# Eight scatter issues of one chunk, moved to the first eight steps of the scan's last chunk

## The chip, the cores and the metric

One Trainium2 chip, one of its cores, one launch. The metric is the device time of that core in microseconds (us), the median of several executions. The core has five engines with queues of their own: TensorE (PE) multiplies matrices, VectorE (DVE) and ScalarE (ACT) work elementwise, GpSimd (POOL) works elementwise and issues the indirect DMAs, SyncE (SP) issues the other DMAs. Each engine runs its instructions in the order of the program and waits on semaphores that other engines or finished DMAs raise.

## What is computed

One layer of a small language model on 32 x 128 = 4096 tokens of width 256. Cut to what matters:

```python
h = level_emb[levels(x)] * 0.15               # 32 possible rows
h = h + attn(layernorm(h))                    # in/out projections around a scan:
    # h_t = exp(A*dt_t) * h_{t-1} + dt_t*B_t*x_t ;  y_t = sum(h_t * C_t)
h = h + ffn(layernorm(h))                     # mixture of experts, 8 experts, top 2
    # each token goes to 2 of 8 experts (capacity 1280), 256 -> 1024 -> gelu -> 256,
    # weighted by its gate and summed
```

## The kernel before, in words

**Scan part.** The tokens are worked on in 8 chunks of 512 (c = 0 to 7), each in 16 steps (g_ or g = 0 to 15; the other engines count half steps, q = 0 to 31). In a step TensorE expands three operands into PSUM out of tables: the decay (`abank`, L1650), the decay times C (`cbank`, L1651) and the input (`bank` or `misc`, L1689 and L1690). ScalarE copies the first two to SBUF (L863 `decay_a`, L874 `copy_ca`), VectorE runs the scan (L1221). GpSimd then makes the even tokens' part (L718 `mul_even`; in steps 4, 9 and 14 VectorE does this, L1227) and multiplies the odd part by C (L742 `mul_odd`). TensorE sums the states of two steps at a time (L1708 `sum_states`), two to three steps behind the scan. The buffer that `copy_ca` writes has four slots, so the copy of a step waits for the even product of four steps before.

**What lies behind a chunk.** After chunk c come, spread over the steps of the two chunks that follow, the output projection (L1721), two normalisations, the router's logits, the choice of two experts and the place of each token in its expert's region (the last of these is L1395, which raises `route_done`). GpSimd then scatters the chunk's rows (input in two halves, gates, token number) into `dispatch_rows` in DRAM: `send` (L748), eight indirect DMAs, for 4 tiles of 128 tokens and 2 experts each. The rows lie in one of two buffers (`payload` and, in the trace, `weights`, which is the name of the array that holds the second one), and each buffer has its own semaphore, `scattered[0]` for even chunks and `scattered[1]` for odd ones. The sends of chunk c are issued while chunk c + 3 is scanned, one after every second step (g_ = 1, 3, ... 15).

**Expert part.** It works on tiles of 256 rows of one expert. The first eight tiles (`E_TILES`) are taken only from the rows of chunks 0 to 4 (`E_CHUNK` = 4), so they can start when the scan is over, while the last chunks are still being normalised and routed. For a tile SyncE loads its rows (L573 `load_x`, with the row number read at L572), TensorE turns them (L1767 `turn_rows`), ScalarE takes the gate and copies them (L924 after a table load of its own, L928, `take_x`), TensorE multiplies (L1789 to L1791 `first_product`, into `bank`), ScalarE applies gelu (L934, L938), VectorE splits (L1501), TensorE multiplies again (L1813 to L1815 `second_product`), VectorE weights (L1520) and GpSimd adds to the output in DRAM (L764). The first loads stand in SyncE's order right behind the last scan chunk:

```python
def first_loads():
    for k in range(2):
        sp_.wait_ge(scattered[k], 16 * 2 * TILES * ((E_CHUNK + 2 - k) // 2))
    sp_.wait_ge(tiles_early, 1)
    sp_.wait_ge(a_ready, a_at["A", NG - 1, 0] + 1)
    sp_.wait_ge(b_ready, b_at["B", NG - 1, 0] + 1)
    for i in range(FR):
        load_x(i, i, True)
```

`scattered[0]` must count the 24 sends of chunks 0, 2 and 4, `scattered[1]` the 16 of chunks 1 and 3; `tiles_early` is VectorE's list of the first eight tiles; the last two say that TensorE has expanded the last step. The first `turn_rows` on TensorE and the first `take_x` on ScalarE also wait for the last scan (`scan_done`). In TensorE's order the last two state sums and the output projection of chunk 7 stand behind the first tile's `first_product`.

Of the kernel before, what the change touches and what calls it, by code (L numbers as in the profile page):

```python
# [60 lines left out]
def program(nc, x_tok, level_emb, w_inT, b_in, w_dtT, b_dt, a_log, w_BT, b_B, w_CT, b_C, d_skip,  # L61
# [5 lines left out]
    with ctx:  # L67
# [238 lines left out]
        E_TILES, E_CHUNK = 8, 4  # L306
# [313 lines left out]
        def _(pool):  # L620
# [73 lines left out]
            def input_own(k):  # L694
                pool.wait_ge(p_dtx, 1)
                wait(pool, q_bval, k)
                g.tensor_tensor(b_own.rearrange(grid, n=STATE),
                                tmps[3][0:COMBOS, k * DQ:(k + 1) * DQ].unsqueeze(2).to_broadcast([COMBOS, DQ, STATE]),
                                dbc[0:COMBOS, HID:HID + STATE].unsqueeze(1).to_broadcast([COMBOS, DQ, STATE]),
                                ALU.mult).then_inc(q_own, 1)  # L700
# [13 lines left out]
            def mul_even(c, g_):  # L714
                n_ = PG * c + g_
                pool.wait_ge(scan_done, n_ + 1)
                pool.wait_ge(ca_copied, n_ + 1)
                g.tensor_tensor(segs(even_part(n_))[:, :, 1:], segs(odd_part(n_))[:, :, 0:SEQ // 2 - 1],  # L718
                                segs(caslot(n_))[:, :, 1:], ALU.mult).then_inc(even_p, 1)

            def clear_later_slots():

                pool.wait_ge(ac_ready, QUARTERS)
                pool.wait_ge(b_table_ready, QUARTERS)
                pool.wait_ge(onehot_ready, 8)
                for k in range(RING0, RING):
                    g.memset(segs(ring[k][:, 0:CHUNK])[:, :, 0:1], 0.0)
                for k in range(ARING0, ARING):
                    g.memset(segs(a_slots[k])[:, :, 0:1], 0.0)
                pool.drain().then_inc(slots_clear, 1)  # L730

            def mul_odd(c, g_):
                n_ = PG * c + g_
                pool.wait_ge(scan_done, n_ + 1)
                if g_ == 0:
                    pool.wait_ge(a_copied, a_at["C", c, 0] + 1)
                if g_ in VEC_EVEN:
                    pool.wait_ge(even_v, evens(VEC_EVEN, n_) + 1)
                else:
                    pool.wait_ge(even_p, evens(POOL_EVEN, n_) + 1)  # L740
                pair = odd_part(n_).rearrange("p (q k) -> p q k", q=2)
                g.tensor_tensor(pair, pair, c_sb[c % 2].unsqueeze(1).to_broadcast([P, 2, PAIRS]), ALU.mult).then_inc(odd_p, 1)  # L742

            def send(cp, j, k):
                if j == 0 and k == 0:
                    pool.wait_ge(route_done, cp + 1)
                    pool.wait_ge(rows_init, 16 * (2 * INIT_PARTS + 1))
                g.indirect_dma_start(  # L748
                    out=rows_dram, out_offset=bass.IndirectOffsetOnAxis(slot_i[cp % 2][:, j, k:k + 1], 0),
                    in_=payload[cp % 2][:, j, :], in_offset=None, bounds_check=last_row,  # L750
                    oob_is_err=False).then_inc(scattered[cp % 2], 16)

            def step(m, u):
                i, s, _ = ahead(m, u, 0)
                pool.wait_ge(f_ys, i + 1)
                pool.wait_ge(f_meta, i + 1)

                if not isinstance(i, int) or i > 0:
                    pool.wait_ge(f_out, sums_sent)
                pool.reg_add(sums_sent, sums_sent, 32)  # L760

                pool.wait_ge(h_stored, 16 * (E_CHUNK + 1 if isinstance(i, int) and i < E_TILES else NCHUNK))
                for k in range(2):
                    g.indirect_dma_start(  # L764
                        out=out, out_offset=bass.IndirectOffsetOnAxis(tok_i[s][:, k:k + 1], 0),
                        in_=y_sb[s][:, k, :], in_offset=None, compute_op=ALU.add,
                        bounds_check=last_sum, oob_is_err=True).then_inc(f_out, 16)
# [3 lines left out]
            def body(c, main, prev, prev2):  # L771

                pairs = [(j, k) for j in range(TILES) for k in range(TOPK)]
                for g_ in range(PG):
                    if main:
                        if c == 0 and g_ == PG - 1:
                            clear_later_slots()
                        if g_ in POOL_EVEN:
                            mul_even(c, g_)
                        mul_odd(c, g_)  # L780
                        if c == 0 and g_ in (3, 7):
                            input_own(g_ // QG + 2)
                    if c >= 3 and g_ % 2 == 1:
                        send(c - 3, *pairs.pop(0))
                if c == NCHUNK + 1:
                    for i in range(BEGUN):
                        step(0, i)

            chunks(body)
            pool.wait_ge(tiles_ready, 1)  # L790
            tile_steps(pool, (step, 0, BEGUN))
# [1132 lines left out]
```

## Time and profile before

| | |
|---|---|
| time, median of 3 runs | 929.38 us (928.35 to 933.91) |
| time of the profiled execution | 927.28 us |
| its span | 925.5 us, 17820 instructions |
| mean granted TensorE clock | 0.831 of full speed |
| PE / DVE / ACT / POOL busy | 76% / 64% / 51% / 54% |
| HBM | 81 GB/s over the span |

The span runs from the first instruction of the profiled execution to the last; the other 1.8 us of its time lie around it. Busy shares are means over stages with different limits: the preparation, the scan up to 504 us, and the expert part behind it. A row of a timeline gives the start, the duration, engine, line, operation and operands, and in brackets how long the engine was idle before and what ended that.

### The profile page before, as it was taken

How to read it: one execution, taken by the hardware profiler on the slowest of the kernel's cores; microseconds unless marked ns; L12 is line 12 of the kernel's file. 1: busy time of each engine (PE TensorE's matmuls, PEld its weight loads, DVE VectorE, ACT ScalarE, POOL GpSimd, SP SyncE). 2: the span in 40 equal slices, each digit the busy share in tenths (PEclk: the TensorE clock that was granted, in tenths of full speed). 3: DMA queues.
4: the chain of work that ended last, by engine and by line, in shares of the span. 5: the costliest groups of instructions: out<-in, count | busy, mean ns of one | idle time of the engine just before them, and what ended most of it. 6: DMA issues, size and time to landing. Idle time of an engine off the chain costs nothing.

```text
span 925.5 us, 17820 instructions
## 1 busy us (share of the span) xinstructions
PE 704.2 (76%) x5348; PEld 454.6 (49%) x5349; DVE 589.0 (64%) x1148; ACT 472.1 (51%) x791; POOL 497.9 (54%) x426
## 2 busy tenths in 40 slices
PE   2144568686877768586693677889999999999992
PEld 1011123231322324133241555768888888888882
DVE  6897878778697896979888164565543333333330
ACT  3243346654546564554742628357755555555550
POOL 3376678865878879698777205352222223322222
PEclk8555669786867877787777799989999999999997
DMA  6999801101121121211201204345633332333222
GB/s 209 272 267 272 211 12 47 46 12 46 42 74 42 36 76 47 64 42 35 63 15 39 78 23 114 89 126 143 160 66 59 48 48 46 51 49 50 46 23 23
DMA packets 63984, 74.30 MB, mean 80 GB/s; under 512 B 5895, under 2 KB 57646, under 8 KB 63664
## 3 DMA queue, kind: packets, MB, share of 16 engines
q1 hardware_dynamic: 51632, 57.90, 22.7%
q0 software_dynamic: 12288, 15.58, 10.1%
q8 instruction: 36, 0.59, 0.3%
q14 instruction: 28, 0.23, 0.1%
HBM read 31.44 MB, written 43.52 MB: 81 GB/s over the span
## 4 chain that ended last, share of the span: by engine, by line
PE 57%; DVE 21%; ACT 8%; issue 8%; DMA 2%; POOL 1%; SPq 1%; POOLq 0%; ACTq 0%; DVEq 0%
PE bank L1789 6%; PE bank L1791 6%; PE ybank L1708 6%; PE bank L1790 6%; DVE weights L1221 6%; PE pre L1721 4%; PE pre L1814 3%; PE pre L1813 3%; PE pre L1815 3%; PE ybank L1813 3%; PE ybank L1814 3%; PE ybank L1815 3%; PE bank L1650 2%; ACT arena L863 2%; PE bank L1689 1%
## 5 line engine op out<-in xcount | busy, mean ns | idle before, releaser
L764 POOL DMA_INDIRECT out<-arena x64 | 102.7, 1605 | 227.3 <-DVE arena L1520 205.6
L742 POOL TENSOR_TENSOR weights<-weights,arena 128x512 f32<-128x512 f32 x128 | 182.7, 1429 | 45.3 <-DVE weights L1227 27.5
L1789 PE MATMUL bank<-arena,weights 128*128 128x256 f16 x512 | 142.2, 278 | 15.0 <-issue 7.4
L934 ACT ACTIVATE arena<-bank 128x512 f32<-128x512 f32 x128 | 76.4, 597 | 133.2 <-PE bank L1791 128.2
L1501 DVE SCALAR_TENSOR_TENSOR arena<-arena 128x512 f16<-128x512 f32 x128 | 87.5, 691 | 85.5 <-ACT arena L938 85.3
L1790 PE MATMUL bank<-arena,weights 128*128 128x256 f16 x512 | 141.4, 276 | 0.0
L1791 PE MATMUL bank<-arena,weights 128*128 128x256 f16 x512 | 141.2, 276 | 0.0
L863 ACT ACTIVATE arena<-bank 128x504 f32<-128x504 f32 x100 | 59.4, 594 | 104.5 <-PE bank L1650 101.4
L1221 DVE TENSOR_TENSOR_SCAN weights<-arena,bank 128x512 f32<-128x512 f32 x58 | 70.2, 1211 | 57.4 <-issue 31.6
L1650 PE MATMUL bank<-arena 64*128 64x256 f16 x256 | 59.6, 321 | 52.7 <-ACT arena L863 15.4
L718 POOL TENSOR_TENSOR weights<-weights,arena 128x504 f32<-128x504 f32 x55 | 70.8, 1286 | 51.0 <-DVE weights L1221 49.3
L1708 PE MATMUL ybank<-weights,sel 128*32 128x512 f32 x512 | 98.2, 852 | 0.0
L938 ACT ACTIVATE arena<-arena 128x512 f16<-128x512 f32 x128 | 80.6, 630 | 5.0
L1813 PE MATMUL ybank<-weights,arena 128*128 x256 | 70.5, 275 | 0.0
L1815 PE MATMUL ybank<-weights,arena 128*128 x256 | 70.4, 275 | 0.0
L1814 PE MATMUL ybank<-weights,arena 128*128 x256 | 70.3, 275 | 0.0
L1813 PE MATMUL pre<-weights,arena 128*128 x256 | 69.8, 273 | 0.0
L1814 PE MATMUL pre<-weights,arena 128*128 x256 | 69.8, 273 | 0.0
L1815 PE MATMUL pre<-weights,arena 128*128 x256 | 69.8, 273 | 0.0
L1689 PE MATMUL misc<-arena 96*128 96x256 f16 x128 | 39.9, 328 | 32.2 <-DVE weights L1221 32.1
L718 POOL TENSOR_TENSOR weights<-weights 128x504 f32<-128x504 f32 x49 | 57.6, 1176 | 10.3 <-DVE weights L1221 9.9
L1789 PEld LDWEIGHTS bank<-arena,weights 128*128 x512 | 50.3, 98 | 24.3 <-issue 16.8
(284 smaller groups left out, 1598.5 us busy)
## 6 DMA issues: line engine op xcount, KB each, us to landing
dispatch_rows<-weights SPq DMA_DIRECT2D x18, 1192.5 KB, 18.1
arena<-in_w SPq DMA_DIRECT2D x64, 256.0 KB, 2.9
arena<-dispatch_rows SPq DMA_DIRECT2D x33, 265.0 KB, 2.9
out<-rows SPq DMA_DIRECT2D x8, 512.0 KB, 3.2
weights<-in_a_log SPq DMA_DIRECT2D x1, 2048.0 KB, 11.7
weights<-level_scratch SPq DMA_DIRECT2D x1, 1024.0 KB, 5.5
out<-arena POOLq DMA_INDIRECT x64, 3.8
weights<-in_w_inT SPq DMA_DIRECT2D x2, 256.0 KB, 3.0
```

Source lines behind the costliest of these rows:

```text
L718: g.tensor_tensor(segs(even_part(n_))[:, :, 1:], segs(odd_part(n_))[:, :, 0:SEQ // 2 - 1], segs(caslot(n_))[:, :, 1:], ALU.mult).then_inc( ...
L742: g.tensor_tensor(pair, pair, c_sb[c % 2].unsqueeze(1).to_broadcast([P, 2, PAIRS]), ALU.mult).then_inc(odd_p, 1)
L764: g.indirect_dma_start(out=out, out_offset=bass.IndirectOffsetOnAxis(tok_i[s][:, k:k + 1], 0), in_=y_sb[s][:, k, :], in_offset=None, compu ...
L1221: v.tensor_tensor_scan(odd_part(n_), aslot(n_), item_bank("B", n_, 0)[:, :], 0.0, ALU.mult, ALU.add).then_inc(scan_done, 1)
L1501: v.scalar_tensor_tensor(h_lo[s][:, 2 * b:2 * b + 2, :], g_sb[b].rearrange(pair, j=2), H_UP, h_hi[s][:, 2 * b:2 * b + 2, :], ALU.mult, ALU ...
L1708: last = mm(ybank[32 * m:32 * m + 32, :], sel[:, blk, :], both_parts(g0 + m // 2, m % 2), start=False, stop=(blk == 3))
L1789: mm(o, wh, x_T[s][:, 0, c, :], start=(c == 0), stop=False)
L1790: mm(o, wh, x_T[s][:, 1, c, :], start=False, stop=False)
L1791: last = mm(o, wl, x_T[s][:, 0, c, :], start=False, stop=(c == 1))
L1813: mm(o, hh, wh, start=(j == 0), stop=False)
L1814: mm(o, hh, wl, start=False, stop=False)
L1815: last = mm(o, hl, wh, start=False, stop=(j == 7))
```

## The change

The eight sends of chunk 4, which are issued while chunk 7 (the last scan chunk) is worked on, stand behind each of the steps 0 to 7 instead of behind the steps 1, 3, 5, ... 15. Those of all other chunks stay where they are.

```diff
--- before.py
+++ after.py
@@ -780,7 +780,10 @@
                         mul_odd(c, g_)
                         if c == 0 and g_ in (3, 7):
                             input_own(g_ // QG + 2)
-                    if c >= 3 and g_ % 2 == 1:
+                    if c == E_CHUNK + 3:
+                        if pairs:
+                            send(c - 3, *pairs.pop(0))
+                    elif c >= 3 and g_ % 2 == 1:
                         send(c - 3, *pairs.pop(0))
                 if c == NCHUNK + 1:
                     for i in range(BEGUN):
```

GpSimd's order at the start of chunk 7, before the change. The first two rows are step 0; `L748` with `payload` and `slot_i` is a send of chunk 4.

```order
L718 TENSOR_TENSOR weights<-weights,arena 128x8x63 [waits ca_copied,scan_done]
L742 TENSOR_TENSOR weights<-weights,arena 128x512 [waits even_p,a_copied,scan_done]
L718 TENSOR_TENSOR weights<-weights,arena 128x8x63 [waits ca_copied,scan_done]
L742 TENSOR_TENSOR weights<-weights,arena 128x512 [waits even_p,scan_done]
L748 DMA dispatch_rows<-payload,slot_i 20736x265 [waits rows_init,route_done]
L718 TENSOR_TENSOR weights<-weights 128x8x63 [waits ca_copied,scan_done]
L742 TENSOR_TENSOR weights<-weights,arena 128x512 [waits even_p,scan_done]
L718 TENSOR_TENSOR weights<-weights 128x8x63 [waits ca_copied,scan_done]
L742 TENSOR_TENSOR weights<-weights,arena 128x512 [waits even_p,scan_done]
L748 DMA dispatch_rows<-payload,slot_i 20736x265
```

The same place after the change:

```order
L718 TENSOR_TENSOR weights<-weights,arena 128x8x63 [waits ca_copied,scan_done]
L742 TENSOR_TENSOR weights<-weights,arena 128x512 [waits even_p,a_copied,scan_done]
L748 DMA dispatch_rows<-payload,slot_i 20736x265 [waits rows_init,route_done]
L718 TENSOR_TENSOR weights<-weights,arena 128x8x63 [waits ca_copied,scan_done]
L742 TENSOR_TENSOR weights<-weights,arena 128x512 [waits even_p,scan_done]
L748 DMA dispatch_rows<-payload,slot_i 20736x265
L718 TENSOR_TENSOR weights<-weights 128x8x63 [waits ca_copied,scan_done]
L742 TENSOR_TENSOR weights<-weights,arena 128x512 [waits even_p,scan_done]
L748 DMA dispatch_rows<-payload,slot_i 20736x265
```

The send with the wait for `route_done` has moved from behind step 1 to behind step 0, and each further step up to step 7 has a send behind it. In GpSimd's whole order nothing is added or taken away.

SyncE's order at the first load, which is the same before and after the change:

```order
L565 DMA out<-rows 128x4x256 [waits h_ready]
L572 TENSOR_LOAD tile_row [waits a_ready,tiles_early,b_ready,scattered1,scattered0]
L572 ISA x2
L573 ISA
L573 DMA arena<-dispatch_rows 128x2x265
```

All five waits of `first_loads` stand on the instruction that reads the first row number.

## Rows read from the trace of the kernel before

**Rows 1.** The page, busy time by engine: us, share of the span, instructions.

```profile
PE 704.2 (76%) x5348; PEld 454.6 (49%) x5349; DVE 589.0 (64%) x1148; ACT 472.1 (51%) x791; POOL 497.9 (54%) x426
```

**Rows 2.** Busy time by stretch: length, busy us of five engines, PEclk, DMA share, GB/s.

```profile
500.00:504.00 4.00, 0.77 (x8) 0.00 (x0) 3.90 (x14) 1.84 (x3) 2.16 (x3) 0.99 0.02 6
504.00:517.00 13.00, 1.03 (x9) 0.80 (x10) 1.55 (x5) 2.56 (x4) 10.27 (x11) 0.50 0.38 113
...
520.00:522.00 2.00, 2.00 (x16) 1.59 (x15) 0.00 (x0) 1.25 (x3) 0.00 (x0) 0.76 0.08 27
...
534.00:536.00 2.00, 0.00 (x0) 0.00 (x0) 0.26 (x1) 2.00 (x3) 0.00 (x0) 1.00 0.00 0
606.00:880.00 274.00, 274.00 (x2589) 244.36 (x2588) 113.91 (x231) 163.74 (x274) 82.00 (x52) 0.99 0.39 74
```

**Rows 3.** Chain that ended last, 504 to 518 us: start us, us, what.

```profile
506.47 2.86 DMA dispatch_rows<-payload,slot_i
...
509.34 0.47 SPq L572
...
510.32 3.13 DMA arena<-dispatch_rows
...
514.41 1.28 ACT L924
...
516.98 0.39 PE bank L1789
```

**Rows 4.** Waits of SyncE's queue, 445 to 520 us: total us, times, longest.

```profile
SPq L572 <- DMA dispatch_rows<-payload,slot_i: 9.5, 1, 9.5
SPq L580 <- PE bank L1650: 3.7, 1, 3.7
...
SPq L581 <- PE misc L1690: 1.6, 1, 1.6
```

**Rows 5.** Timeline of SyncE, 493 to 525 us: start us, us, instruction.

```profile
494.05 0.38 SPq L565 DMA_DIRECT2D out<-rows  x1
```

**Rows 6.** Timeline of VectorE, end of the scan: start us, us, instruction.

```profile
502.53 1.21 DVE L1221 TENSOR_TENSOR_SCAN weights<-weights,misc 128x512 f32<-128x512 f32 x1
```

**Rows 7.** Timeline of TensorE, 480 to 516 us; idle time before in brackets.

```profile
486.30 1.07 PE L1708 MATMUL ybank<-weights,sel 128*32 128x512 f32 x8
...
513.59 1.01 PE L1767 MATMUL misc<-ident,arena 128*128 128x128 f16 x8 [12.82 <-DMA arena<-dispatch_rows]
```

**Rows 8.** Timeline of GpSimd, 440 to 600 us; idle time before in brackets.

```profile
472.87 1.08 POOL L718 TENSOR_TENSOR weights<-weights 128x504 f32<-128x504 f32 x1 [0.55 <-DVE weights L1221]
...
476.28 1.09 POOL L718 TENSOR_TENSOR weights<-weights 128x504 f32<-128x504 f32 x1 [0.92 <-DVE weights L1221]
477.51 1.27 POOL L742 TENSOR_TENSOR weights<-weights,arena 128x512 f32<-128x512 f32 x1
478.93 0.99 POOL L748 DMA_INDIRECT dispatch_rows<-payload,slot_i  x1 [0.16 <-issue]
479.94 1.10 POOL L718 TENSOR_TENSOR weights<-weights,arena 128x504 f32<-128x504 f32 x1
...
484.48 1.27 POOL L742 TENSOR_TENSOR weights<-weights,arena 128x512 f32<-128x512 f32 x1 [2.02 <-DVE weights L1227]
...
488.17 1.27 POOL L742 TENSOR_TENSOR weights<-weights,arena 128x512 f32<-128x512 f32 x1
489.40 1.09 POOL L718 TENSOR_TENSOR weights<-weights 128x504 f32<-128x504 f32 x1
...
558.23 0.98 POOL L748 DMA_INDIRECT dispatch_rows<-payload,slot_i  x1 [40.49 <-DVE slot_i L1395]
```

**Rows 9.** Timeline of ScalarE, 480 to 520 us.

```profile
486.88 0.59 ACT L874 ACTIVATE arena<-bank 128x512 f32<-128x512 f32 x1
```

**Rows 10.** Waits of TensorE, 517 to 620 us: total us, times, longest.

```profile
PE bank L1738 <- ACT weights L891: 7.2, 2, 4.2
PE bank L1789 <- ACT arena L934: 4.9, 1, 4.9
```

## The prediction, made before the changed kernel ran

> **What bounds the kernel now.** I read the page first, then the busy time by stretch, then the chain that ended last between the two parts of the program. The page says that TensorE is the busiest engine, with 76% of the span [rows 1]. By stretch this splits: from 606 to 880 us TensorE is busy in every microsecond, at a granted clock of 0.99, while between 504 and 517 us it works for 1.03 of 13 us, at 0.50 [rows 2]. The first stretch can't be shortened by issuing anything earlier; the second one is a hole. The chain [rows 3] says what fills it: the last send of chunk 4 is issued at 506.47 and lands after 2.86; SyncE reads the row number and has the first load out at 510.32; that lands after 3.13, near 513.45; ScalarE reads the expert's number, loads a table (514.41, 1.28), copies the turned rows, and the first product starts at 516.98. TensorE shows the same from its side: 12.82 us idle ahead of L1767, ended by the load of `dispatch_rows` [rows 7].
>
> So the last send is the late one, as long as nothing else in the list of SyncE's waits comes as late. The waits of SyncE's queue give them in order [rows 4]: 3.7 us for the last decay expansion (L580), 1.6 us for the last input expansion (L581), then 9.5 us for the scatter. They begin when the store of 494.05 is issued, after 0.38 [rows 5]: 494.43 + 3.7 + 1.6 = 499.7, and 499.7 + 9.5 = 509.2, which meets the 509.34 of the chain. Without the scatter wait SyncE goes on at 499.7.
>
> **What the change removes: the term that counts.** The eight sends are the same; the last of them moves from behind step 15 to behind step 7. Before, step 7's products are done at 478.78 (477.51 + 1.27) and the next send goes out at 478.93 [rows 8]; even with the delay worked out below the last send of chunk 4 is issued near 482 and lands near 485, some 15 us before SyncE asks. The first load then goes out at 499.7 + 0.98 (509.34 to 510.32 in the chain [rows 3], which is the work of reading the row number) = 500.7 and lands, after the same 3.13, at 503.8. Behind it stands one wait more, which is met today: the last scan ends at 502.53 + 1.21 = 503.74 [rows 6], and ScalarE and TensorE both want it. So both conditions are met at about 503.8, the load by a tenth later. From there the path is the one of today: 516.98 − 513.45 = 3.5 us to the first product, now at 507.3. The shift is 513.45 − 503.8 = **9.65 us**. If the load took 1 us less, nothing more would come of it, since the scan ends at 503.74; if it took 4.1, the gain would be 8.7.
>
> **What it adds: four sends earlier in GpSimd's queue.** Of the eight places steps 1, 3, 5 and 7 have their send already, so the sends behind steps 0, 2, 4 and 6 are new and those behind 9, 11, 13 and 15 are gone. A send costs its queue what the rows show: L742 at 477.51, send at 478.93, next product at 479.94 is 2.43 us from product to product; without a send it is 488.17 to 489.40, 1.23 us [rows 8]. One send pushes what is behind it by 1.2 us. The lag over today's times grows by that at steps 0, 2, 4: 3.6 us ahead of step 6. Then GpSimd's idle times eat some of it [rows 8]: 0.55 ahead of 472.87 leaves 3.05, the send of step 6 makes it 4.25, 0.92 ahead of 476.28 leaves 3.3 for steps 7 and 8, 2.02 ahead of 484.48 leaves 1.3, and the send that is gone behind step 9 takes back 1.2. From step 10 on, GpSimd is where it is today, and later its pace is set by the scan, with free time where sends stood.
>
> Who waits for the late products? Two. TensorE sums steps 6 and 7 at 486.30 [rows 7]; step 7's product would be done at 478.78 + 3.3 = 482.1, 4.2 us ahead of that. ScalarE's copy of step 12 (486.88 [rows 9]) needs the even product of step 8, today 479.94 + 1.10, then 484.4: 2.5 us ahead. The other sums and copies that need steps 0 to 9 have more than that. So I cost the new sends at nothing on the path. The cover is the lead of 2.5 us; every microsecond of lag above it would hold `copy_ca`, and with it the scan.
>
> The price of a send is the term that the rows don't fix, since none of them was issued at just these times. From below: 0.98, beside an idle VectorE (558.23 [rows 8]). From above: doubled, 2.4 per send; four of them and less idle time to absorb give a lag near 8 us at step 8, so 5 to 6 us over the lead, of which the scan would lose as much at most. I take 1.2, the row of this chunk itself; the eight of before are in the same chunk beside the same busy VectorE.
>
> By the Trainium skill ("SBUF — State Buffer", section "Who interferes with whom") GpSimd and VectorE share a port pair, and a VectorE instruction in a two-port mode that is running keeps GpSimd from writing descriptors until it ends. The send at 478.93 beside a VectorE that is almost fully busy takes 0.99 against 0.98 beside an idle one [rows 8], so the trace shows next to none of it. By that rule a moved send could be held once, for the length of a VectorE instruction.
>
> **The clock.** From 500 to 504 TensorE is granted 0.99 and works for only 0.77; from 504 on 0.50. Over 520 to 522 the mean is 0.76, so it rises near 521, and the first product, from 516.98 on, runs about 4 us at 1.2 instead of 2.4 GHz, which costs about 2 us [rows 2, 3]. After the change TensorE has nothing from 500.77 (513.59 − 12.82 [rows 7]) to 503.8, then the transposes, 2.4 us of nothing, then the first product. I take it that the clock falls as today and rises as late as today: no term. If it didn't fall, the start would gain 2 us more; the 2 us of 534 to 536, idle throughout, were at 1.00 [rows 2]. That is one case below. The Trainium skill ("TensorE: Matmul & The Clock Gate", section "What's actually happening") has the array at half rate after idle time and at full rate after sustained work; the fall at 504 agrees with that, and by that rule the sum stays as it is.
>
> **Where the shift goes.** Behind 517 us every wait on TensorE hangs on work that starts from this tile or stands behind it in an engine's order: 4.9 us for the gelu of a tile, 7.2 us in two waits for ScalarE's copies of turned rows [rows 10]. None of them hangs on a time that stays put. The sends of chunk 5 go out 1.3 us earlier than today, behind step 15. Then 606 to 880 is solid TensorE work [rows 2], which moves as a block. I count the whole shift to the end.
>
> **Sum.** 927.28 − 9.65 = 917.6 us for the profiled execution. It was 2.1 us below the median of 929.38, so against the runs: 929.38 − 9.65 = **919.7 us**, 1.04% less. About 1% is what a measurement of this kernel can tell from no change, so this lies on that edge.
>
> **The rivals.**
> 1. *The clock pays or costs more.* Moving everything by 9.65 us moves the later light stretches too. With no fall at 504: 917.7. With one fall more, or one rise later, 2 to 3 us: 922.5. For it: the level changes several times between 504 and 610; against it: nothing says which way.
> 2. *The scan chunk gives back part.* GpSimd's products of steps 0 to 8 run up to 4.25 us later than today beside a VectorE that is nearly always busy from 478 to 504; if their collisions hold the last scan by 2 to 5 us, that is lost one for one: 922 to 925. Against it: from step 10 on all times are today's.
> 3. *Slower.* The place is `copy_ca` of step 12, with its lead of 2.5 us. For the sum to turn, the scan would have to end 9.65 us later, so the lag at step 8 would have to be 2.5 + 9.65 = 12 us, with four sends at over 3.5 us each in place of 1.2. Just past that: 931. No send in this trace is near it.
> 4. *It does nothing, or the gain is absorbed.* Were another condition of SyncE as late as the scatter (the early list, the expansions), the time would stay at 929. The waits [rows 4] speak against it; absorption behind 517 us would give 925 to 929, and the solid stretch speaks against that.
>
> **How the numbers follow.** The forecast as worked out, 918.5 to 921: 0.50. Rival 1: 0.15 for the gain (917 to 918.5), 0.12 for the cost (921 to 923). Rival 2: 0.12. Rival 3: 0.04. Rival 4: 0.07. The bounds of the load's landing (up to 1 us less) and the clock's cases give 917 to 923 as the likeliest case's own range. For 8 in 10 I go from 915.5 (the kept clock's 917.7, less the 1.0 us by which the lowest run of before lies under the median, less 1 for a second stretch that keeps its clock) to 925, the end of rival 2. Over 1% faster means below 920.1: a little over half of the forecast, most of what gains by the clock and of little else: 0.53. Within 1%: 0.42. Slower by over 1%: 0.05.
>
> **What would show it.** Right, if in the new profile the last send of `payload` is issued near 482, SyncE's wait for the scatter is gone, the first load is out near 500.7, L1767 starts near 503.9, the first product near 507.4, and the stretch of solid TensorE work begins near 596. The last scan should still end near 503.7, and L874 of step 12 near 486.9. Wrong, if the last scan ends over 2 us later (rival 2), if the load goes out late after some other wait (rival 4), or if the first product is early and 606 isn't (a gain absorbed). The granted clock by stretch decides rival 1.

## The result, and the profile after

The changed kernel takes **919.89 us** (median of 7, 919.03 to 922.19) against 928.35 us for the one before in the same comparison (median of 7, 926.58 to 934.57): a ratio of 0.9911, with an interval of 0.989 to 0.9932. By the ratio that is 8.3 us less (6.3 to 10.2); the two medians lie 8.5 us apart. The forecast was 9.65 us less and 919.7 us, reckoned from a median of 929.38 us for the kernel before. The profiled execution took 919.34 us.

The page of the changed kernel begins:

```profile
span 917.6 us, 17820 instructions
PE 702.3 (77%) x5348; PEld 453.6 (49%) x5349; DVE 589.1 (64%) x1148; ACT 472.0 (51%) x791; POOL 498.2 (54%) x426
```

The span is 7.9 us shorter with the same instructions, and every engine is busy for as long as in [rows 1], TensorE within 2 us. So the time came out of idle time. The new lines add three to the numbers of lines behind the change: L1789 is now L1792, L1221 is L1224, L1650 is L1653, L924 is L927, L1767 is L1770.

The chain that ended last, where [rows 3] had the scatter:

```profile
499.87 0.40 PE bank L1669
...
500.91 0.46 SPq L572
...
501.88 2.88 DMA arena<-dispatch_rows
...
505.71 1.28 ACT L927
...
507.21 0.92 ACT arena L931
...
508.28 0.39 PE bank L1792
```

No scatter is in it. SyncE goes on when TensorE has expanded the last step, reads the row number at 500.91, has the load out at 501.88, and the first product starts at 508.28 instead of 516.98. The waits of SyncE's queue from 440 to 515 us, against [rows 4]:

```profile
SPq L580 <- PE bank L1653: 4.4, 1, 4.4
...
SPq L581 <- PE misc L1693: 1.6, 1, 1.6
```

The 9.5 us for the scatter are gone, and none of the waits of the list has taken their place: what is left are the two for the expansions. TensorE and VectorE at the end of the scan, against [rows 6, 7]:

```profile
504.89 0.61 PE L1770 MATMUL misc<-ident,arena 128*128 128x128 f16 x8 [3.09 <-DMA arena<-dispatch_rows]
508.28 0.39 PE L1792 MATMUL bank<-arena,weights 128*128 128x256 f16 x1 [2.78 <-ACT arena L931]
```

```profile
502.85 1.21 DVE L1224 TENSOR_TENSOR_SCAN weights<-weights,misc 128x512 f32<-128x512 f32 x1
```

TensorE's hole ahead of the first transposes has shrunk from 12.82 us to 3.09. The last scan ends at 504.06. The busy time by stretch, against [rows 2]:

```profile
504.00:508.00 4.00, 0.61 (x8) 0.46 (x8) 1.83 (x7) 2.28 (x3) 3.47 (x4) 0.73 0.54 150
508.00:510.00 2.00, 1.72 (x9) 1.21 (x10) 0.00 (x0) 1.40 (x2) 1.62 (x2) 0.50 0.22 38
...
512.00:514.00 2.00, 2.00 (x17) 1.64 (x16) 0.00 (x0) 1.05 (x3) 1.70 (x2) 0.83 0.27 96
514.00:516.00 2.00, 2.00 (x23) 1.79 (x22) 0.00 (x0) 1.86 (x4) 1.39 (x3) 1.00 0.19 68
...
596.00:872.00 276.00, 274.44 (x2590) 244.46 (x2591) 115.75 (x234) 163.79 (x274) 83.56 (x53) 0.99 0.38 74
```

The granted clock (the last column but two) still falls to the half level behind the scan and rises after some 4 us of first products. TensorE's last long hole ends at 597.50 instead of 605.70 (6.67 and 6.61 us idle ahead of the same instruction); from there on it is busy throughout, 8.2 us earlier than before.

**One scale for all kernels.** To compare the traces I cut each at four places. A is the start of the first scan of the last chunk. The chunk is the time from there to the start of its last scan. B is the time from A to the first product. C is the time from the first product to the store of the last chunk's rows, and D what is left of the span. All in us:

| kernel | A | chunk | B | C | D | median (range, executions) |
|---|---|---|---|---|---|---|
| before | 452.2 | 50.3 | 64.8 | 35.9 | 372.6 | 928.35 (926.58 to 934.57, 7) |
| before, second | 453.4 | 49.0 | 63.3 | 38.4 | 372.4 | 929.21 (one) |
| before, third | 454.6 | 50.3 | 64.8 | 35.9 | 372.7 | 929.62 (one) |
| changed | 450.7 | 52.1 | 57.5 | 36.1 | 373.2 | 919.89 (919.03 to 922.19, 7) |
| changed, second | 451.3 | 52.1 | 57.5 | 36.1 | 372.9 | 919.45 (918.83 to 923.90, 5) |
| changed, third | 452.5 | 52.1 | 57.4 | 36.1 | 373.0 | 920.21 (917.30 to 922.12, 4) |
| sends left out | 454.3 | 51.4 | 57.0 | 36.3 | 371.7 | 920.12 (919.52 to 921.22, 4) |
| all behind step 15 | 458.0 | 48.5 | 71.8 | 36.2 | 372.9 | 938.23 (936.20 to 940.61, 5) |
| done by step 12 | 453.8 | 51.2 | 56.0 | 38.1 | 372.5 | 919.30 (916.98 to 923.69, 6) |
| all behind step 7 | 453.1 | 51.7 | 56.4 | 40.9 | 372.5 | 923.39 (917.25 to 925.53, 10) |
| table loaded early | 452.2 | 52.2 | 56.2 | 41.2 | 372.5 | 923.56 (921.56 to 925.83, 10) |
| idle products, one place | 458.0 | 51.1 | 55.8 | 35.5 | 372.8 | 921.39 (919.45 to 923.86, 4) |
| idle products, two places | 453.2 | 51.2 | 55.9 | 34.1 | 373.6 | 918.06 (914.67 to 920.46, 6) |
| all three together | 453.8 | 50.2 | 54.3 | 34.0 | 372.1 | 917.11 (913.48 to 918.46, 6) |

Two things stand out. D hardly moves (371.7 to 373.6). And A scatters from 450.7 to 458.0 although the work ahead of it is the same in the same order in all of them (but for one small memset in the two kernels with the early table); it differs by 1.7 us between three profiles of the changed kernel and by 2.3 between those of before. So a single span carries an error of some us that does not come from the edit, and I read the edit from B and C. C is not free of such scatter either: one profile of before has 38.4 us against 35.9 in the other two.

In B the changed kernel gained **6.8 us**: 57.5 against 64.3, the mean of the three profiles of before. In the two profiles of the first comparison it was 7.2 us, and there the parts are plain. From the start of the last scan to the landing of the load it was 10.9 us (502.53 to 513.45 [rows 3, 6]) and is now 1.9 (502.85 to 504.76): 9.0 us less. From the landing to the first product it was 3.53 and is 3.52. But the chunk took 52.1 instead of 50.3 us: **1.8 us given back**.

### The profile page after: what moved, and what is told of

It is laid out like the page before. It is cut to its first block, busy times and chain, and to the rows that moved or that the text cites. A ratio compares the mean times of both kernels' runs of the same rounds, so it can differ in the third digit from the quotient of the medians.

```text
span 917.6 us, 17820 instructions
## 1 busy us (share of the span) xinstructions
PE 702.3 (77%) x5348; PEld 453.6 (49%) x5349; DVE 589.1 (64%) x1148; ACT 472.0 (51%) x791; POOL 498.2 (54%) x426
## 3 DMA queue, kind: packets, MB, share of 16 engines
q0 software_dynamic: 12288, 15.58, 10.2%
## 4 chain that ended last, share of the span: by engine, by line
PE 59%; DVE 21%; ACT 8%; issue 8%; DMA 1%; SPq 1%; POOL 0%; POOLq 0%; ACTq 0%; DVEq 0%
PE bank L1792 6%; PE ybank L1711 6%; PE bank L1794 6%; PE bank L1793 6%; DVE weights L1224 5%; PE pre L1724 4%; PE pre L1817 3%; PE pre L1818 3%; PE pre L1816 3%; PE ybank L1816 3%; PE ybank L1817 3%; PE ybank L1818 3%; PE bank L1653 2%; ACT arena L866 2%; PE bank L1692 2%
## 5 line engine op out<-in xcount | busy, mean ns | idle before, releaser
L1792 PE MATMUL bank<-arena,weights 128*128 128x256 f16 x512 | 142.4, 278 | 15.4 <-issue 7.3
L1224 DVE TENSOR_TENSOR_SCAN weights<-arena,bank 128x512 f32<-128x512 f32 x58 | 70.2, 1210 | 57.2 <-issue 32.5
L1653 PE MATMUL bank<-arena 64*128 64x256 f16 x256 | 59.9, 322 | 54.6 <-ACT arena L866 15.7
L1692 PE MATMUL misc<-arena 96*128 96x256 f16 x128 | 39.8, 328 | 33.4 <-DVE weights L1224 33.2
L1792 PEld LDWEIGHTS bank<-arena,weights 128*128 x512 | 50.3, 98 | 24.7 <-issue 17.1
```

Source lines behind the costliest of these rows:

```text
L1224: v.tensor_tensor_scan(odd_part(n_), aslot(n_), item_bank("B", n_, 0)[:, :], 0.0, ALU.mult, ALU.add).then_inc(scan_done, 1)
L1792: mm(o, wh, x_T[s][:, 0, c, :], start=(c == 0), stop=False)
```

## The experiments

**The two kernels again, and again.** Both were run unchanged once more here, and a third time beside the last experiments.

> The changed kernel once more. Between the start of the first scan of the last chunk and the start of its last scan the kernel before took 502.53 - 452.22 = 50.3 us, the changed one 502.85 - 450.7 = 52.1. Theory A (the four earlier sends push GpSimd's products into VectorE's short operations): 51.5 to 52.5 again, first load near 51 us after the first scan, time 919 to 921. Theory B (the 1.8 us are scatter from run to run): anywhere from 50 to 52.5.

> The kernel before once more, for the same two marks. Theory A: 50 to 50.6 us from first to last scan start again. Theory B: anywhere from 50 to 52.5. Both: the first load about 7.8 us after the last scan's start, since the last send holds it.

Measured: 0.9899 (0.986 to 0.9937). The chunk of the changed kernel is 52.1 us long in both profiles, to a tenth at every scan start. Before had 49.0 in this profile and 50.3 in the first; its scans 5 and 6 stand 4.6 us apart instead of 5.9, and the rest of the chunk is the same. These 1.3 us go with TensorE's clock: scan 6 starts 0.1 us behind an expansion that TensorE makes after an output projection, and where scan 6 stands at 18.0 us, the granted clock was at 0.5 from about 11.5 to 15 us of the chunk; where it stands at 19.3, from about 11 to 17.5 us. All fourteen profiles fall into these two groups (18.0: before, second; all behind step 15; both with idle products; all three together). So the changed kernel, 19.3 in each profile, is best compared with the first and third profile of before. Which steps the scan loses time in, from its starts:

| scan start, us from the first | 4 | 5 | 6 | 8 | 10 | 12 | 15 |
|---|---|---|---|---|---|---|---|
| before | 9.7 | 13.4 | 19.3 | 24.6 | 32.1 | 39.8 | 50.3 |
| before, second | 9.7 | 13.4 | 18.0 | 23.3 | 30.8 | 38.5 | 49.0 |
| changed | 9.2 | 12.3 | 19.3 | 24.6 | 33.8 | 41.6 | 52.1 |

At steps 4 and 5 the changed kernel is ahead, by about 0.5 and 1.2 us, which scan 6 with its wait for TensorE takes back; at steps 6 and 8 it is where before is. Between the scans of steps 8 and 11 it takes 11.9 us instead of 9.5, and between 11 and 12 it regains 0.6. So the loss of 1.8 us is made behind step 8.

**Left out.** The eight sends of chunk 4 aren't issued at all and the counts that wait for them are lowered; the rows of chunk 4 are missing from the output.

```diff
 if c == E_CHUNK + 3:
-    if pairs:
-        send(c - 3, *pairs.pop(0))
+    pass
```

> The eight sends of chunk 4 are left out, with the counts that wait for them lowered (the rows of chunk 4 are missing from the expert part, whose tiles and instructions stay the same). Theory A: from first to last scan start 50 us or less, since GpSimd is never late, and the time is 1 to 2.5 us below the changed kernel, 917.5 to 919. Theory B: as the changed kernel, 919.9. If the clock alone took the missing microsecond: in-chunk time near 50 in all kernels, and 919 to 920 here.

Measured: 920.12 us, ratio 0.9898 (0.9866 to 0.993), as good as the changed kernel. B is 57.0 against 57.5. So the gate is gone as fully with the sends moved as with no sends at all. But the chunk is 51.4 us, not the 50.3 of before: taking all sends away doesn't give the chunk of before back. From step 8 to 10 it takes 7.1 us, but from 10 to 11 3.8, where before takes 1.9. So a longer chunk needs no sends. What makes it is read below.

**All of them at the end.** The opposite of the change: all eight behind step 15.

```diff
 if c == E_CHUNK + 3:
-    if pairs:
+    for _ in range({15: 8}.get(g_, 0)):
         send(c - 3, *pairs.pop(0))
```

> All eight sends of chunk 4 behind step 15. If the last send is the gate: it goes out at about 506.5 + 7 x 1.28 = 515.5, 9 us later than in the kernel before, and the time is 928.4 + 9 = 937 us, less up to 1 us that the scan chunk gains without sends. If something else held the first load before: 928 to 929.

Measured: 938.23 us, ratio 1.0078 (1.0039 to 1.0116). The chain of this kernel:

```profile
519.45 2.73 DMA dispatch_rows<-payload,slot_i
522.19 0.46 SPq L572
523.16 3.13 DMA arena<-dispatch_rows
...
527.24 1.28 ACT L927
...
529.81 0.39 PE bank L1792
```

The waits of SyncE's queue in it, 480 to 530 us:

```profile
SPq L572 <- DMA dispatch_rows<-payload,slot_i: 17.3, 1, 17.3
```

The same links with the last send later, and a wait of 17.3 us in place of 9.5: the last send stands 12.9 us behind the start of the last scan instead of 3.9, and the first product 23.3 instead of 14.4. The send's time moves the start of the expert part one for one, in this direction too. The chunk, with no send of chunk 4 in it, is the shortest of all, 48.5 us. B is 71.8, 7.5 us over the mean of before, and the median is 8.0 us over that of before in the same comparison (930.23).

**Done by step 12.** Four sends at the places of before, and four behind steps 9 to 12.

```diff
 if c == E_CHUNK + 3:
-    if pairs:
+    for _ in range({1: 1, 3: 1, 5: 1, 7: 1, 9: 1, 10: 1, 11: 1, 12: 1}.get(g_, 0)):
         send(c - 3, *pairs.pop(0))
```

> Sends of chunk 4 behind steps 1, 3, 5, 7, 9, 10, 11, 12: up to step 9 GpSimd's order is that of the kernel before. Theory A (late products block VectorE's short operations of steps 9 to 11): from scan 8 to scan 10 it takes 7.5 us as before, not 9.2 as in the changed kernel, from first to last scan 0.5 to 2 us less than there, and the time is 0.5 to 2 us under the changed kernel, 918 to 919.5. The last send goes out near 496, lands near 499, and is not the gate. Theory B (the loss has another cause, such as the granted clock): in-chunk time as in the changed kernel, time 919.5 to 920.

Measured: 919.30 us, ratio 0.9901 (0.9867 to 0.9935), as good as the change. Its last send and SyncE's wait for it:

```profile
498.49 1.00 POOL L748 DMA_INDIRECT dispatch_rows<-payload,slot_i  x1 [0.15 <-issue]
```

```profile
SPq L572 <- DMA dispatch_rows<-payload,slot_i: 0.3, 1, 0.3
```

The send went out 2.5 us later than I expected, and SyncE waited 0.3 us for it. So this is about the last moment that is early enough: the change pays because the last send is ahead of about 498 us, not because it is in the first eight steps. Scans 8 to 10 take 7.5 us here, as before. The chunk is 51.2 us all the same, 0.9 over before: it loses 1.9 us from step 12 to 14, beside the later sends, and gains 0.9 ahead of that. B is 1.5 us shorter than in the changed kernel, 0.9 of it in the chunk and 0.7 behind it, since here the load lands before the last scan ends and in the changed kernel 0.7 us after it. C is longer by 2 us, and there the clock was low once more, as read below.

**All behind step 7.** A burst of eight, the price of the queue made as large as the order allows.

```diff
 if c == E_CHUNK + 3:
-    if pairs:
+    for _ in range({7: 8}.get(g_, 0)):
         send(c - 3, *pairs.pop(0))
```

> All eight sends behind step 7: GpSimd is free until then and then 10.3 us late at step 8. If a lag beyond the lead of copy_ca (2.5 us) holds the scan, step 12's copy comes 7.8 us late less the idle time of 2 us there, so 5 to 6 us more from first to last scan, about 56 us, and 923 to 926. If ScalarE and the scan never wait for GpSimd: 50 to 52 us and 919 to 921.

Measured: 923.39 us, ratio 0.9926 (0.9894 to 0.9958). I had looked for a chunk of about 56 us; it is 51.7. ScalarE does wait for GpSimd's even products, 3.63 us in one place and 1.32 in another:

```profile
491.49 0.60 ACT L877 ACTIVATE arena<-bank 128x512 f32<-128x512 f32 x1 [3.63 <-POOL weights L718]
```

In the changed kernel no row of ScalarE in this chunk waits for GpSimd. But this wait didn't reach the scan: behind it VectorE works on without a hole, in the other instructions that stand in its order. So even eight sends in a row (about 10 us) don't show that `copy_ca` holds the scan. The 1.4 us that the chunk lost over before were lost elsewhere. From step 8 to 11 the scan is the fastest of all kernels (9.1 us), as GpSimd made no products while it issued the burst. Its late products then fell on VectorE's short instructions behind scan 14, which in the other kernels take 0.21 to 0.22, 0.19 and 0.19 us:

```profile
500.32 1.29 DVE L1382 TENSOR_TENSOR mul<-hot,pos 128x64 f32<-128x64 bf16 x1
501.64 0.98 DVE L1385 TENSOR_TENSOR slot<-kept 128x32 f32<-128x32 f32 x1
...
502.79 1.24 DVE L1388 TENSOR_TENSOR slot<-slot,row_base 128x32 f32<-128x32 f32 x1
```

These three alone are longer by 2.9 us, and from scan 14 to scan 15 it is 5.8 us instead of 2.9.

**The table of ScalarE loaded early.** With the scatter gone, the table load (505.71, 1.28) stands on the chain behind the landing. One activation with the same table, of one element, is put ahead of the wait for the load.

```diff
 act.wait_ge(scan_done, NG)
+A(early_tab[:, 1:2], early_tab[:, 0:1], ACT.Tanh)
 take_x(0, 0, 0)
```

> The changed kernel with one added 1x1 Tanh on ScalarE behind its wait for the last scan and ahead of its wait for the first load, so that the table load (1.28 us at 505.71 in the changed kernel) needn't follow the load. If ScalarE is what follows the landing of the rows: the path from landing to first product is 3.5 - 1.28 = 2.2 us, and the time 1.3 us less, about 918.6. The last scan ends at 504.06 and the load lands at 504.76, so up to 0.7 of the 1.28 us may still show behind the landing: 0.6 us at least. If TensorE's turning of the rows or the clock holds it: 919.5 to 920.

Measured: 923.56 us, ratio 0.995 (0.9931 to 0.9969). The forecast of about 918.6 failed: this is 3.7 us slower than the changed kernel. The load did move:

```profile
505.67 1.28 ACT L962 ACT_TABLE_LOAD   x1 [1.28 <-DVE weights L1227]
```

The first product comes 1.43 us behind what it waits for instead of 2.78 (B is 56.2, 1.3 less than in the changed kernel), and C is 5.1 us longer. The stretches of this kernel and of the changed one (second profile):

```profile
527.00:530.00 3.00, 1.50 (x6) 1.41 (x7) 1.23 (x1) 1.79 (x4) 0.00 (x0) 0.63 0.00 0
530.00:536.00 6.00, 6.00 (x15) 3.15 (x13) 0.76 (x2) 1.53 (x2) 0.00 (x0) 0.50 0.00 0
```

```profile
527.00:530.00 3.00, 1.77 (x10) 1.28 (x11) 1.23 (x1) 2.24 (x4) 0.00 (x0) 1.00 0.00 0
530.00:536.00 6.00, 6.00 (x36) 4.44 (x37) 2.80 (x12) 0.81 (x1) 0.00 (x0) 1.00 0.00 0
```

In both kernels TensorE waits 3.02 us for ScalarE's copy ahead of the turning of chunk 6's rows. In one the granted clock goes to 0.50 behind it, and TensorE gets through 15 instructions in 6 us; in the other it stays at 1.00, and it is 36. The work, its order and the wait there are the same; what differs is when it stands, and that the half clock behind the scan lasted 5 to 6 us from the first product on and not 4 to 5. Which of these decides is not shown. The kernels that are done by step 12 and that send behind step 7 have a C of 38.1 and 40.9, and the second profile of before, with 38.4, has 0.55 at that place.

**Idle products for the clock.** 20 products on data at hand, into a bank that is free, stand ahead of the first tile's waits; in a second kernel 12 more stand in the 3 us hole. They write nothing that is read.

```diff
+def keep_clock(n, scans):
+    if n:
+        pe.wait_ge(scan_done, scans)
+        pe.wait_ge(w_lo, pieces_before(0))
+    for _ in range(n):
+        mm(bank[3][:, :], ident16[:, :], wsec(0, W1H, 0, CHUNK), start=True, stop=True)
...
+    keep_clock(20, NG - 1)
     pe.wait_ge(scan_done, NG)
```

> The changed kernel with 20 matmuls of 512 columns, whose result nobody reads, in TensorE's idle time between its last state sum and the first tile. They take 20 x 0.213 = 4.3 us at full clock, from about 501.8 to 506.1 in the changed kernel's times, so TensorE turns the first rows late but before ScalarE's table is in (507.1). If the granted clock costs the first product what the rows of before say (about 4 us at half rate): the clock is at 1.00 there, the second idle hole comes 2 us earlier, time 2 us less, 917.5 to 918. If the clock falls anyway: as the changed kernel or 0 to 1 us above.

> The same, and 12 more such matmuls (2.6 us) in the hole of 3.0 us between the two turns of normalised rows behind the second tile, where the clock fell in some of the profiled runs and not in others. Between the first product and the store of the last chunk's rows it was 35.9 to 36.3 us without the fall and 38.1 to 41.2 with it. If that fall is what spreads the times: 36 us or less here in every run, a narrower spread of times, and a median of 917 to 918. If not: as warm_first.

Measured: 921.39 us with the first (0.9914, 0.9882 to 0.9947) and **918.06 us** with both (0.9877, 0.9847 to 0.9906). TensorE in the kernel with both:

```profile
502.70 4.49 PE L1837 MATMUL bank<-weights,ident 128*128 128x512 f16 x20 [0.19 <-DVE weights L1224]
507.03 0.61 PE L1770 MATMUL misc<-ident,arena 128*128 128x128 f16 x8
509.04 0.28 PE L1792 MATMUL bank<-arena,weights 128*128 128x256 f16 x1 [1.40 <-ACT arena L931]
```

```profile
502.00:509.00 7.00, 5.45 (x36) 2.41 (x28) 5.09 (x18) 4.08 (x7) 4.37 (x4) 1.00 0.44 116
509.00:526.00 17.00, 16.67 (x144) 12.02 (x144) 3.26 (x8) 16.06 (x27) 7.12 (x8) 1.00 0.18 59
526.00:529.00 3.00, 2.57 (x14) 1.84 (x13) 1.20 (x1) 2.23 (x3) 0.00 (x0) 1.00 0.00 0
```

The first products take 0.28 us each instead of 0.39 and 0.42, and the granted clock is 1.00 in all three stretches: C is 34.1 instead of 36.1. So the half clock behind the scan costs the changed kernel **2.0 us**, which is what the case "if it didn't fall" of the prediction had. With the first set alone I had expected 917.5 to 918 and got 921.4. Its profile has the same B as the kernel with both sets (55.8) and first products at the full clock, but a C of 35.5, 1.4 us longer, since the clock fell to the half level for about 3 us behind the hole that the second set fills; and its A is 458.0. The median of four executions doesn't settle what that set is worth by itself.

**All three together.** The sends done by step 12, the early table, 17 and 12 idle products.

> Sends behind steps 1, 3, 5, 7, 9, 10, 11, 12, the early table load, 17 and 12 idle matmuls. By theory A and the clock together: 1.4 us from the table, 2 from the first product's clock, 0 to 1 from the sends' places, and no fall in the second hole: 915 to 917. If the parts hide each other (the first product then waits for TensorE's turning of rows): 917 to 918.

Measured: **917.11 us**, ratio 0.9872 (0.9844 to 0.99), the lowest median of all, though its range and that of the kernel with idle products alone (918.06) overlap. B is 54.3 and C 34.0. The early table shows too, now that the clock no longer takes back what it gives: from the start of the last scan to the first product it is 4.1 us, against 4.7 in the kernel with idle products and in the one that is done by step 12. The runs beside it:

> The changed kernel a third time, beside the three above on the same chip. Theory A: 52.1 us from first to last scan start for a third time, although the scan may start elsewhere. Theory B (scatter): another value. The time 919 to 921; how far the start of the last chunk's scan moves (452.2, 453.4 before, 450.7, 451.3 in the changed kernel) says how much of a difference of two single profiles is not the change's.

> The kernel before a third time, for three marks: the start of the last chunk's first scan (452.2, 453.4 before; 450.7, 451.3, 452.5 in the changed kernel), from there to the last scan's start (50.3, 49.0; 52.1 three times), and from there to the first product (64.8, 63.3; 57.5, 57.5, 57.4). If the first mark is scatter: anywhere from 450.7 to 454, or further. By theory A: 49.0 or 50.3 for the second, depending on whether the clock is low at the output projection of that chunk (1.3 us), and 63.3 or 64.8 for the third. By theory B: other values.

The changed kernel took 920.21 us on the same chip, 3.1 us more (the two ranges overlap between 917.3 and 918.5); its ratio to before was 0.9903 (0.9868 to 0.9938), so the three ratios of this kernel lie within 0.12%.

## Why the prediction came out as it did

**What bounded the start of the expert part: right.** The last send of chunk 4 was the late one. The wait for it is gone from SyncE's queue, the same sends placed later give 938.2 us through the same links, and with no send at all the time is that of the changed kernel.

**The last send near 482: right enough.** It goes out at 480.37, 1.6 us earlier, since the chunk began 1.5 us earlier, which the edit doesn't explain. The price of 1.2 us a send between products also holds.

**The load out at 500.7, landed at 503.8: late by 1.** It went out at 501.88, took 2.88 instead of 3.13 and landed at 504.76. SyncE was held by the last expansion, and TensorE made the expansions ahead of that at the half clock. The same row in before and in the changed kernel:

```profile
497.35 0.27 PE L1690 MATMUL bank<-arena 96*128 96x256 f16 x1
```

```profile
497.83 0.42 PE L1693 MATMUL bank<-arena 96*128 96x256 f16 x1
```

SyncE's wait for the decay expansion grew by it from 3.7 to 4.4 us; in the kernels with idle products, where the clock was up again by then, it is 3.7. So the load, not the scan, is late by 0.7 us now; I had the two a tenth apart. Counted from the start of the last scan the load lands 0.6 us later than forecast (1.9 against 1.3).

**From the landing to the first product 3.5 us: right** (3.52).

**The failed step is "so I cost the new sends at nothing on the path".** It was sized at 0 and measured 1.8 us (52.1 against 50.3 us; against the mean of three profiles of before 2.2, which mixes in the 1.3 us of TensorE's clock in one of them). The last scan ended near the forecast's 503.7, at 504.06, only because the chunk began 1.5 us earlier. I looked for it in `copy_ca` and in the state sums, with leads of 2.5 and 4.2 us, and both covers held. It came in elsewhere: through VectorE's own instructions. GpSimd in the changed kernel, around steps 8 to 10:

```profile
480.37 1.00 POOL L748 DMA_INDIRECT dispatch_rows<-payload,slot_i  x1 [0.16 <-issue]
481.40 1.10 POOL L718 TENSOR_TENSOR weights<-weights,arena 128x504 f32<-128x504 f32 x1
482.64 1.27 POOL L742 TENSOR_TENSOR weights<-weights,arena 128x512 f32<-128x512 f32 x1
...
485.94 1.10 POOL L718 TENSOR_TENSOR weights<-weights 128x504 f32<-128x504 f32 x1
```

VectorE in the same time:

```profile
477.84 1.00 DVE L1261 TENSOR_SCALAR nrm<-mv 128x4 f32<-128x4 f32 x1
...
480.86 1.70 DVE L1322 TENSOR_TENSOR eq<-lg,top 128x32 f32<-128x32 f32 x1
...
482.85 1.11 DVE L1327 SCALAR_TENSOR_TENSOR hot<-cs,eq 128x32 bf16<-128x32 f32 x1
...
486.12 1.00 DVE L1324 TENSOR_TENSOR_SCAN cs<-segmask,eq 128x32 f32<-128x32 f32 x1
...
489.81 1.27 DVE L1358 CAST weights<-tok_f 128x4 int32<-128x4 f32 x1
```

The same place in the kernel before:

```profile
479.31 1.78 DVE L1258 TENSOR_SCALAR nrm<-mv 128x4 f32<-128x4 f32 x1
...
483.10 0.16 DVE L1319 TENSOR_TENSOR eq<-lg,top 128x32 f32<-128x32 f32 x1
...
483.55 0.19 DVE L1324 SCALAR_TENSOR_TENSOR hot<-cs,eq 128x32 bf16<-128x32 f32 x1
...
485.90 0.25 DVE L1321 TENSOR_TENSOR_SCAN cs<-segmask,eq 128x32 f32<-128x32 f32 x1
...
489.41 1.10 DVE L1353 TENSOR_SCALAR tok_f<-tok_f 128x4 f32<-128x4 f32 x1
```

Three instructions of the choice of experts, of 0.16, 0.19 and 0.25 us, take 1.70, 1.11 and 1.00. Each ends as a product on GpSimd ends: 482.56 beside 482.50, 483.96 beside 483.91, 487.12 beside 487.04. In before GpSimd had nothing to do from 482.46 to 484.48 (2.02 us idle [rows 8]), and there the choice for chunk 6 ran free. I had read this hole as room that absorbs the lag. It was also the time in which no product of GpSimd stood beside VectorE, and the lag filled it: 0.79 us of the hole are left. The three are longer by 3.2 us in sum. But before was not free of such holds. There L1258 took 1.78 us instead of 1.00 (the shortest in any profile is 0.16), and behind scan 11 three were caught, with 0.62, 1.20 and 1.10 us (L1348, L1351, L1353), where in the changed kernel it was two, with 0.94 and 1.27. The changed kernel is 0.8 us shorter by the first and 0.6 by the second, and 3.2 less 0.8 less 0.6 is the 1.8 us that the chunk lost.

The kernel without the sends shows that it isn't the sends as such: with no lag at all two of its short instructions were caught.

```profile
487.34 1.11 DVE L1321 TENSOR_TENSOR eq<-lg,top 128x32 f32<-128x32 f32 x1
...
488.74 1.12 DVE L1326 SCALAR_TENSOR_TENSOR hot<-cs,eq 128x32 bf16<-128x32 f32 x1
```

Its GpSimd had products at 487.31 (1.09) and 488.54 (1.27). What decides is where the products fall among VectorE's short instructions, and any shift of either engine deals that anew. All fourteen profiles bear this out from scan 8 to scan 15. For each VectorE instruction in that stretch I took what it lasted beyond the shortest that the same instruction lasted in any profile ("longer"), and VectorE's idle time. What is left of the stretch is the same everywhere, to 0.2 us. "Held in the choice" counts the instructions of the choice of experts (L1317 to L1346 of the kernel before) that took over 0.4 us. All times are in us:

| profiles | held in the choice | steps 8 to 11 | steps 8 to 15 | longer | idle | left |
|---|---|---|---|---|---|---|
| before (3) | 0 | 9.5 | 25.7 | 4.3 | 0.7 | 20.7 |
| done by step 12 | 0 | 9.5 | 26.6 | 5.3 | 0.7 | 20.7 |
| all three together | 0 | 9.5 | 26.9 | 5.5 | 0.7 | 20.7 |
| all behind step 7 | 0 | 9.1 | 27.1 | 4.6 | 1.7 | 20.8 |
| all behind step 15 | 1 | 9.3 | 25.2 | 3.5 | 0.9 | 20.8 |
| sends left out | 2 | 10.9 | 26.8 | 4.6 | 1.3 | 20.9 |
| changed (3), table loaded early | 3 | 11.9 | 27.5 | 6.1 | 0.7 | 20.7 |
| idle products, one and two places | 4 | 12.1 | 27.8 | 5.7 to 5.8 | 1.3 | 20.8 |

Each of the instructions there that is longer by over 0.2 us ends 0.02 to 0.08 us behind a product on GpSimd. So the chunk's 1.8 us are VectorE's longer instructions (6.1 against 4.3 us) and nothing else: the idle time is the same. The kernel that is done by step 12 keeps GpSimd's queue as it was up to step 9, and with it the free 2 us; its own holds come in steps 12 and 13.

The Trainium skill ("SBUF — State Buffer", section "Who interferes with whom") says that a VectorE instruction with two inputs from SBUF contends with a GpSimd instruction that reads SBUF, over a port pair that the two engines share, and that the one which starts first keeps it for its whole length. The trace agrees for the choice of experts: the instructions held there have two inputs, the reductions with one (0.15 to 0.17 us) are never held, and in four of its five cases shown for the changed kernel and the one without sends the product began first. Two inputs are not the whole of it in this trace, since TENSOR_SCALAR and CAST on 128x4 (L1258, L1353, L1358), with one, were held too. And two of the cases differ in the order: L1322 began at 480.86, 0.54 us ahead of the product of 481.40, and L1258 of before at 479.31, 0.64 us ahead of the one of 479.94. Each began beside the send in front of the product, and was held to the product's end all the same. I had quoted the section for the sends, where it weighed nothing, and not for the products that the sends displace.

**The clock: no term, right behind the scan only.** There it fell and rose as before, and C is the same to 0.2 us. The price of the fall, about 2 us, was right too, by the kernels with idle products. But the level at the last expansions, at which the prediction didn't look, cost 0.7 us as read above.

**The whole shift is carried to the end: right, nearly.** The first product comes 8.7 us earlier, the solid stretch behind 597.5 begins 8.2 us earlier, and the span ends 7.9 us earlier. The 0.8 us between lie in C (0.2) and D (0.6), within what D scatters.

**Rivals.** Rival 2 is true in small: the collisions are its mechanism, at 1.8 us where it had 2 to 5. It lay below its own lower bound, and so the sum stayed near the forecast. Rival 3 is excluded at this size of lag: no copy waited in the changed kernel, and in the burst, where one waited 3.63 us, the scan didn't wait for it. Rival 4 is excluded. Rival 1 didn't happen behind the scan here, but does at one edit's distance: C is 5.1 us longer in the kernel with the early table.

**The balance.** In the first comparison's two profiles B gained 7.2 us where 9.65 were forecast. The 2.4 us between are 1.8 for the longer chunk and 0.6 for the late load. The medians say 8.3 us (6.3 to 10.2), more than B. In the three profiles of each kernel the rest lies in what the edit doesn't touch: A, whose mean is 453.4 us in before and 451.5 in the changed kernel, and C, where one profile of before had a fall of the clock more (38.4). For the other executions, which have no profile, this is not shown. That the median came within 0.2 us of 919.7 is therefore in part luck: the median of before was 1.0 us below the one that the forecast started from, and A gave back some of what the two missed terms took. What moves A from execution to execution stays open.

## What to carry to other kernels

Ask which of the conditions of a gate comes last and which would be next: this change was worth the distance between the two and no more, and the last place that is early enough does as well as the first. An engine's idle time is not only room for its lag; look at what the other engine runs in it, here short instructions of VectorE beside GpSimd's products. Such holds are there before an edit too, so compare the sums of both sides, and not the worst rows of one. And where the granted clock falls behind a hole of TensorE in some profiles and not in others, an edit worth 1.3 us can move the stretch by 5, as the early table did, so look at the clock by stretch before judging the edit, and cover the hole with idle products if nothing else can stand there.

## What the runs showed of the hardware

- A short VectorE instruction of 0.16 to 0.25 us took up to 1.8 us beside a GpSimd product, and ended 0.02 to 0.08 us behind it. Beside sends alone, in the burst, those of the choice took 0.17 to 0.22 us. The longest holds came where a send stood in front of the product, and began beside the send: 1.77 to 1.78 us in the three profiles of before, 1.69 to 1.70 in those of the changed kernel. Why is open.
- From scan 8 to scan 15, the sum of what VectorE's instructions took beyond their shortest, VectorE's idle time and 20.7 to 20.9 us give the scan's time in all fourteen profiles.
- Of the eight sends in the burst seven took 0.98 to 1.00 us and one 1.47, beside a busy VectorE; of those of the changed kernel one took 1.25.
- After the same idle time of TensorE, 3.02 us ahead of the same instruction, the granted clock went to 0.50 in some kernels and stayed at 1.00 in others. With 12 idle products in it, it stayed at 1.00.
- Sends in a row go out every 1.28 us (519.45, 520.73, 522.02), 0.98 each and 0.30 between them.
- The start of the last chunk scattered from 450.7 to 458.0 us between profiles, and by 1.7 us between three profiles of one kernel.
